# A graph network's KAN stage: the layer-two rows are added by the gathering DMA instead of by VectorE

## The diff under test

The buffer `hd` and the VectorE add are gone. GpSimd holds until the load of `yd` of this group has landed, and the seven indirect DMAs then add their rows onto it in the DMA engines. A hold ahead of the copy of the indices waits until the gathers of group g-2 have landed; before, that was the wait for the add of group g-2. VectorE's normalise waits for the gathers alone.

```diff
-        hd, yd, h, ht = two("hd", [P, G, D]), two("yd", [P, G, D]), two("h", [P, G, D]), two("ht", [P, G * D])
+        yd, h, ht = two("yd", [P, G, D]), two("h", [P, G, D]), two("ht", [P, G * D])
...
                     if not first:
-                        hold(pool, m.passed, s_x3, g - 1)
+                        hold(pool, m.passed, s_hd[slot], i * (16 * G))
                     stage_columns(pool, nc, m, numbers, m.dst_idx[o], i, slot, s_num, g + 1)
-                    gather(pool, hd[slot], m.h2_table, numbers[slot], s_hd[slot])
+                    hold(pool, m.passed, s_yd[slot], i * 16 + 16)
+                    for k in range(G):
+                        pool.indirect_dma_start(yd[slot][:, k, :], None, m.h2_table,
+                                                bass.IndirectOffsetOnAxis(ap=numbers[slot][:, k:k + 1], axis=0),
+                                                compute_op=ALU.add).then_inc(s_hd[slot], 16)
...
                 dve.wait_ge(s_hd[slot], i * (16 * G) + 16 * G)
-                dve.wait_ge(s_yd[slot], i * 16 + 16)
-                v.tensor_tensor(yd[slot][:, :, :], yd[slot][:, :, :], hd[slot][:, :, :], ALU.add).then_inc(s_x3, 1)
-                dve.wait_ge(s_x3, g + 1)
```

More of the change, by code:

```diff
@@ L1874, in kan @@
         dots = ctx.enter_context(nc.psum_tensor("kan_dots", [P, 512], F32))
-        s_num, s_step, s_x3, s_norm, s_h, s_turned, s_ht, s_tanh, s_silu, s_near, s_square, s_cube, s_dots, s_taken, s_mult, s_kept, s_made = (
-            sem(n) for n in ("numbers_staged", "step", "x3_made", "norm", "h_made", "h_turned", "ht_made", "tanh_made", "silu_made",
+        s_num, s_step, s_norm, s_h, s_turned, s_ht, s_tanh, s_silu, s_near, s_square, s_cube, s_dots, s_taken, s_mult, s_kept, s_made = (
+            sem(n) for n in ("numbers_staged", "step", "norm", "h_made", "h_turned", "ht_made", "tanh_made", "silu_made",
                              "near_made", "squared", "cubed", "dots_made", "dots_taken", "multiplied", "values_kept", "constants_made"))
```

## What the kernel has to compute

```python
x = x + L2(relu(layernorm(x)), ...)            # layer two
h = relu(layernorm(x))
bases = b_splines(h, grid)                     # cubic, 8 for each feature
HW_KAN = silu(h) @ base_weight.T + bases.reshape(N, -1) @ spline_weight.reshape(128, -1).T
e = leaky_relu((h @ W @ a[:128])[src] + (h @ W @ a[128:])[dst], 0.2)
att = exp(e - m[src]) / denom[src]             # softmax over the edges of one src
x = x + segment_sum(att[:, None] * HW_KAN[dst], src)
```

## The kernel as it stood

| what | value |
| --- | --- |
| median of 2 runs | 4778.3 us (4776.22 to 4780.37) |
| span of the profiled execution | 4779.9 us |
| KAN stage, first gather to last keep | 3856 to 4347 us |
| 4000 to 4100 us: busy PE, DVE, ACT, POOL | 97.55, 87.93, 82.51, 51.59 us |
| the same: granted clock, DMA share | 0.93, 0.20 |
| one group in the middle of the stage | 16.34 us (adds start at 4066.74 and 4083.08) |
| first four adds start | 3867.00, 3876.81, 3886.63 and then with the pace of TensorE |
| first h ends | 3875.8 us |

### Profiler output for the unedited kernel

One profiled execution on the slowest core, in us unless ns is written; L12 is line 12 of the kernel. 1 busy time (PEld: TensorE's weight loads), 2 busy tenths in 40 slices (PEclk: granted clock), 3 DMA queues, 4 the chain that ended last, 5 costly groups with the idle time before them and its releaser, 6 DMA issues. The chain is left out here.

```text
span 4779.9 us, 40329 instructions
## 1 busy us (share of the span) xinstructions
PE 1131.2 (24%) x7088; PEld 998.6 (21%) x7088; DVE 2758.2 (58%) x7590; ACT 1073.9 (22%) x1882; POOL 3036.2 (64%) x3303
## 2 busy tenths in 40 slices
PE   0000005650000015554300000002222249993000
PEld 0000004540000014444300000002122148983000
DVE  7400775434469136666681564887666658887643
ACT  0000333210000014444220000332111148884100
POOL 0476775767777767777577676776777765540376
PEclk9999999875555556666655555555555569996555
DMA  9200332327777112222050222331111122110122
GB/s 387 62 1 12 99 93 109 115 89 264 248 259 266 33 57 91 84 85 89 27 201 28 69 80 66 95 92 60 64 65 65 60 68 56 54 50 0 49 85 69
DMA packets 168224, 459.72 MB, mean 96 GB/s; under 512 B 66346, under 2 KB 69756, under 8 KB 168176
## 3 DMA queue, kind: packets, MB, share of 16 engines
q1 hardware_dynamic: 67932, 271.30, 15.9%
q0 software_dynamic: 87808, 123.63, 9.9%
q10 hardware_dynamic: 12436, 64.31, 3.4%
HBM read 195.06 MB, written 269.97 MB: 97 GB/s over the span
## 5 line engine op out<-in xcount | busy, mean ns | idle before, releaser
L644 POOL DMA_INDIRECT h_table<-t_d,t_numbers x392 | 424.5, 1083 | 174.7 <-issue 133.4
L644 POOL DMA_INDIRECT out_x<-f_row,f_numbers x392 | 405.0, 1033 | 171.2 <-issue 106.0
L637 POOL DMA_INDIRECT rec_slot<-in_records,rec_numbers x392 | 411.4, 1049 | 150.4 <-issue 107.1
L2047 PE MATMUL kan_val<-w_kan,kan_cube 128*128 128x128 f32 x2352 | 281.2, 283 | 0.0
L2047 PEld LDWEIGHTS kan_val<-w_kan,kan_cube 128*128 128x128 f32 x2352 | 280.4, 201 | 0.0
L637 POOL DMA_INDIRECT kan_hd<-h_table,kan_numbers x196 | 231.1, 1179 | 74.7 <-issue 52.8
L790 POOL DMA_INDIRECT dinv_table<-dinv_value,dinv_numbers x196 | 226.4, 1155 | 76.4 <-issue 51.2
L637 POOL DMA_INDIRECT dense_xd<-in_x,dense_numbers x196 | 208.1, 1062 | 76.0 <-issue 52.4
L1296 ACT ACTIVATE at_h<-at_hg,at_shift,at_rstd 128x128 f32<-128x128 f32 x196 | 78.4, 480 | 786.9 <-DVE at_shift L670 786.9
L1330 PE MATMUL at_turned<-ident,at_h 128*128 128x128 f32 x392 | 97.5, 426 | 644.8 <-ACT at_h L1296 594.6
L805 POOL DMA_INDIRECT dinv_value<-dinv_table,dinv_numbers x196 | 202.7, 1034 | 74.1 <-issue 53.1
(11 more groups left out here) (343 smaller groups left out, 5260.4 us busy)
## 6 DMA issues: line engine op xcount, KB each, us to landing
h_table<-table_zeros SPq DMA_DIRECT2D x71, 704.0 KB
dense_in<-in_x SPq DMA_DIRECT2D x55, 896.0 KB, 6.8
out_x<-dense_out ACTq DMA_DIRECT2D x55, 896.0 KB, 7.1
h_table<-w_zeros SPq DMA_DIRECT2D x32, 832.0 KB, 3.5
h_table<-t_zeros SPq DMA_DIRECT2D x28, 832.0 KB
x_src<-l_got SPq DMA_DIRECT2D x28, 448.0 KB, 3.0
x_dst<-dense_xd ACTq DMA_DIRECT2D x28, 448.0 KB, 3.0
at_xs<-x_src SPq DMA_DIRECT2D x28, 448.0 KB, 3.6
```

Source lines behind the costliest of these rows:

```text
L637: pool.indirect_dma_start(out[:, k, :], None, table, bass.IndirectOffsetOnAxis(ap=stage[:, k:k + 1], axis=0)).then_inc(sem, 16)
L644: pool.indirect_dma_start(table, bass.IndirectOffsetOnAxis(ap=stage[:, k:k + 1], axis=0), rows[:, k, :], None, bounds_check=N - 1, oob_is_ ...
L2047: ins = nc.tensor.matmul(val[slot][:, k, :], part[:, k * D:(k + 1) * D], m.w_kan[:, n, :], start=False, stop=False)
```

## Measured

New time over old: 1.0179, so slower.

The changed kernel took 4866.3 us (median of 2 runs, 4865.83 to 4866.69) against 4778.3: a ratio of 1.0179, 95% interval 1.016 to 1.0198. It is 88 us slower. The prediction was 4811, with a range up to 4858: the direction was right, but 33 us were forecast and 88 measured.

The account below looks back on a forecast made before the run. The prediction took a closed yd-buffer chain to pace the KAN stage at 17.4 us a group against 16.34: some 27 us over 25 groups, about 6 at the start, 1 saved at the end, about +32. Forecast 4811 us, range 4785 to 4858.

Parts of the forecast that it names:

- the ring: KAN stage: one yd buffer's load, gathers, add-free normalise and h form a closed chain, 33.8 us for two groups before adding cost.
- the drain: End of a group's last gather to its landing: 1.6 us, plus an estimated 1 us for reading, adding and writing back.
- the high side: KAN stage: adding gathers issue or drain markedly slower, each 0.3 us putting 26 us on the stage; slower by over 2% 0.07.
- +6 us up to the third normalise: KAN stage start: first gathers wait for their load, the third for the first h and 3.5 us more; about 6 us.
- the 15.9 us that TensorE waited for silu: KAN stage: most that taking the 1.08 us add off VectorE 28 times could give back; the rest hides under TensorE.
- The 1 us that the last group was to save: End of the KAN stage: the last group saves 1 us, subtracted in the forecast sum.

## Looking back

### Why the prediction was wrong in size, though it named the ring

**The main cause.** The change closes a ring. The gather adds onto the buffer that the plain load fills, so it can't start before that load, and the load waits until ScalarE has read the buffer for h, two groups earlier. With adding gathers the ring takes 37.86 us for two groups, where the kernel before took 32.68. The same ring with plain gathers made the kernel 4806.0 us, 27 above the kernel before; adding in the DMA engines made it 4866.3, 60 more. Of those 60, 41 lie in the turns of the ring and 9 at its start, because GpSimd issues an adding gather in 1559 ns instead of 954 and the ring has seven of them in a row; 8 lie ahead of the stage. With four yd buffers in place of two and the gathers still adding, the kernel took 4781.8 us, 1.0004 (0.9994 to 1.0013) of the kernel before: the slow gathers cost what they do because they stand in the ring.

**The adding gather was mis-sized: this is the step that failed.** The prediction gave seven adding gathers the 10.3 us that seven plain ones take, plus an estimated 1 us for the last one's reading, adding and writing back. It put the cost on the drain, the time from the end of the last issue to the landing. It lies in the issue: GpSimd is busy 1559 ns for an adding gather against 954 for a plain one at the same place, and seven took 13.88 us in one turn of the ring, against 10.41 for seven plain ones. The drain hardly changed: at the start of the stage the last gather's end to the first statistics is 1.86 us (3882.46 to 3884.32), against 1.59 to the first add in the kernel before. A turn is 3.6 us longer than with plain gathers (37.86 against 34.28), and 25 groups are 41 us longer (469.8 against 429.0), where the prediction had 1 us a turn, 12 in all. It did name slower issue as the high side, at 26 us for each 0.3 us a gather, but its range ended just short of the 0.6 measured: 4810 + 52 = 4862. That this lies within 5 us of the result is in part luck, as the drain in it is some 10 us too dear and the stage began 9.5 us later, which it did not have.

**Why the issue is longer is only in part known.** An adding gather goes out in 144 packets and a plain one in 32, for the same bytes: the whole program with adding gathers has 109,760 packets in GpSimd's queue where the one before has 87,808, and one single adding gather put into the kernel before brought 144. That making more packets is what keeps GpSimd busy for 0.6 us more fits this, but no run shows it apart.

**The start was mis-sized for the same reason.** The prediction had +6 us up to the third normalise. With plain gathers in the ring it was 36.7 us into the stage against 30.9, +5.8. With adding ones it was +15.1, because here GpSimd issues nearly without a break and every gather is 0.6 us longer.

**The ring itself was sized well.** The sum was 33.8 us for two groups of plain gathers with no add (17.6 to the end of h, 3.5 the load, 0.8 the holds, 10.3 the gathers, 1.6 the landing). With plain gathers it measured 34.28. The kernel before with one more wait, which held its plain gathers until the load had landed, took 4819.6 us, a turn of 35.04.

**The add saved next to nothing here, as forecast, but not because TensorE hid it.** In the ring its 1.08 us is worth 0.8 us in a turn of two groups (35.04 against 34.28). The prediction also held that without a ring a shorter VectorE chain could give back no more than the 15.9 us that TensorE waited for silu, as the rest hides under TensorE. That limit was wrong. All that VectorE waited for from 3950 to 4250 us, first in the kernel before, then in the one with four buffers (total us, times, longest):

```profile
DVE kan_cube L1937 <- ACT kan_cube L1989: 24.9, 37, 1.1
DVE kan_cube L1940 <- ACT kan_cube L1994: 30.0, 40, 1.1
```

VectorE never waited for TensorE or for a gather there. Its own work, with 1.3 to 1.6 us a group of waiting for ScalarE's cubes, filled the 16.35 us of a group before, add included, and the 15.4 us with four buffers. The 25 groups took 384.6 us instead of 408.9, 24 us less, and 25 adds are 27 us. So before the change it was the chain of VectorE, with its waits for ScalarE, and not TensorE that set the pace, as far as these rows show; no run kept the add and had four buffers. The 1 us that the last group was to save did not show either: from its normalise to the next stage's first product took 62.5 us, against 61.6.

**What the prediction did not have.** The KAN stage began 9.5 us later in the profile after. A single adding gather put at the end of the old loop lengthened plain gathers in all stages from 944 to 947 ns to 952, and that kernel took 1.0026 (1.0017 to 1.0036) of the time of before, 8 to 17 us more. So part of the 88 us has nothing to do with where the adding gathers stand; how much of the 9.5 us it is stays open, as the profile of that kernel, one of its shortest executions, has the stage begin only 1.7 us later.

**Who makes the descriptors.** The Trainium skill, page "DMA: Bandwidth & Descriptors", section "SWDGE vs HWDGE vs iDMA", says that accumulating DMAs can only come from GpSimd, where a program computes the descriptors. That fits the row: the extra time is GpSimd's, 1559 ns against 954. The Trainium skill, same page, section "Anatomy of one DMA", calls descriptor generation "small, variable" and adds: "You can emit a lot of descriptors before the incremental cost shows up". In this kernel the measurement decides otherwise: 0.6 us more for each of the same 128-row gathers, seven in a row and then waited for, cost 41 us in the turns of the ring and 9 at its start.

### What to carry to other kernels

An accumulating DMA merges two buffers into one, and with them two independent transfers into a chain: before making one, add up the ring (use, free, load, gather, land) against the pace of the busiest engine times the number of buffers. If it is longer, give the target more buffers; here two more, in the room that the dropped tile left, brought the kernel from 4866 back to 4782 us, which is the time of before and no gain. Price the adding gather by GpSimd's issue time, not by its bytes, and look at the waits of the engine that the add is taken off, not only at TensorE's busy share, to see whether the add was on the path.

### What the runs showed of the hardware

- An indirect DMA of 128 rows of 512 B from HBM, issued by GpSimd: 954 ns busy when it overwrites, 1559 when it adds in fp32, 1.25 and 1.85 us from one to the next. From the end of the last issue to the first use of the rows are 1.6 and 1.8 to 1.9 us.
- The same gather is 32 packets in the DMA queue when it overwrites and 144 when it adds; the bytes are the same. From 3850 to 4400 us this queue held 8.9% of the 16 DMA engines' time before and 19.6% after.
- A program that holds one adding indirect DMA has its plain gathers in the other stages at 952 ns instead of 944 to 947, also in stages that ran 3 ms before it. The scatters into out_x did not change (982 ns in the kernels before and after). The cause was not looked for.
- A copy of indices on GpSimd right behind the gathers takes 0.78 us in the change (median; up to 1.53), 1.69 with four buffers, and 0.19 to 0.21 in the kernels whose gathers don't add.
- TensorE's granted clock was 0.93 in 4000 to 4100 with the engine busy 97.55 us (before), 0.88 at 87.32 us (after), and 0.94 at 100.00 us (four buffers). As a mean of the stretch it fell by 0.05 with the gaps of the ring, and stayed far above its half level, 1.2 of 2.4 GHz.
